# Three steps of products a bank: a 64x64 own half, 32x32 crossing and 32x32 halo products on disjoint tiles, with eight accumulating banks and the later halos by way of DRAM

## The chip, the cores and the metric

The kernel runs on the 8 cores of one Trainium2 chip, one image of the batch on each, with the same weights and constants everywhere and nothing exchanged between cores. The metric is the device time in microseconds of the slowest core. The trace shown here is that of core 4, the slowest of the profiled execution. TensorE is called PE below, VectorE DVE, ScalarE ACT, GpSimd POOL, SyncE SP.

## What is computed

Four layers follow each other on an image of 32 channels of 384x384 in fp32. Each layer normalises by group (16 groups of two channels) and adds a 3x3 convolution of the normalised image to the image. Layers 0, 2 and 3 of the reference are depthwise convolutions with taps that a small network makes from the channel means; layer 1 is a dense 32-to-32 convolution of signs:

```
x = x + _L0_conv_ref(_gn(x), L0_conv_w1, L0_conv_b1, L0_conv_w2, L0_conv_b2)
x = x + _L1_conv_ref(_gn(x), L1_conv_W)              # signs of _gn(x), signs of W
x = x + _L2_conv_ref(_gn(x), L2_conv_w1, L2_conv_b1, L2_conv_w2, L2_conv_b2)
x = x + _L3_conv_ref(_gn(x), L3_conv_w1, L3_conv_b1, L3_conv_w2, L3_conv_b2)

# inside L0, L2, L3:
pooled = x.mean(axis=(2, 3)); hdn = relu(pooled @ w1 + b1)
kernels = (hdn @ w2 + b2).reshape(b, NK, K, K)
out = lax.conv_general_dilated(xg, wgt, ..., feature_group_count=b * NK)   # one 3x3 filter per channel
```

The change touches the three depthwise layers, which the program calls d = 0, 1, 2 (the reference's L0, L2, L3). The dense layer stands between d = 0 and d = 1.

## The kernel before, in words

**Layout.** The image is interleaved over the 128 partitions: a partition holds one residue of the row number modulo 8 and of the column number modulo 16 (16 x 8 = 128), and 48 x 24 = 1152 values of each of the 32 channels. So a neighbour in the image is another partition at the same place, except at the seam, where row 8 follows row 7 (a shift by 24 values) and column 16 follows column 15 (a shift by one value). The partitions fall into four blocks of 32; a block holds two of the eight row residues.

**Products.** With weights that are zero except near the diagonal, a 3x3 convolution is a matrix product over partitions. An accumulator bank in PSUM holds 384 of the 1152 values of one channel (a third) for all 128 partitions; a layer has 96 banks, taken in 8 rounds of 4 channels (12 banks). A block of outputs needs its own block of inputs and the two blocks beside it, so each bank takes, for each of four input blocks, three fp32 products on 32x32 tiles of the array (`center_products`, through `tile_product`, L1054, read from `y` and written `acc<-y,arena` in the profile). What crosses a column seam comes from halo lines, copies of image lines shifted by one value that lie in the arena beside lines of constants, on another four 32x32 products (`halo_products`, `acc<-arena` in the profile). That is 16 products a bank. One row strip of the array (32 input partitions) works on one bank at a time, and the four strips on four different banks: in a step of the schedule each strip q does the three centre products of its bank or the four halo products. Five steps serve four banks:

```
for step in range(5 * (LAYER_BANKS // 4) + 3):
    for q in range(BLOCKS):
        m, kind = divmod(step - q, 5)      # kind < 4: center_products, else halo_products
```

PE waits by semaphore for the strip before (`rows_done`) in each bank. Six of the eight banks accumulate; banks 6 and 7 hold small sums, the taps and two tables.

**Weights.** DVE builds the weights of a round from the taps (`center_weights` L786, L794, `halo_weights` L803, L810), a round ahead of PE. **Evictions.** Pairs of banks are copied from PSUM to `y`, alternately by ACT (L646) and DVE (L896, L899), in d = 1 by ACT alone. In d = 1 DVE takes statistics of what was written (L906, L912); in d = 0 ACT also turns pairs of channels into signs (L657), with a mean that PE sums over partitions with 16 small 32x32 products a round (`sign_sums`, L1119), and POOL sends the signs to DRAM (L461). In d = 2 SP stores the result (L486).

**Halo copies.** `copy_halos` (L410) copies the halo lines straight to the arena, from DRAM in d = 0 and from `y` in d = 1, 2, half of them issued by SP, half by POOL. Six sets are copied: for d = 0 and d = 1 rounds 0-1 and rounds 2-7, for d = 2 two halves. POOL then zeroes two strips of each set (`mend`, L576) and PE's first halo product of a set waits for that (`halos_done`). SP also loads the input (L480), the lines of constants (L494, twice 16 copies) and the signs back (L472). Before each layer `layer_taps` (L1025 to L1050) makes the taps on PE; its `turn_over` products (L1025) only keep PE busy.

## Time and profile before

| | us |
|---|---|
| median of the 3 runs | 702.68 |
| lowest, highest | 702.14, 712.68 |
| the profiled execution's own time | 700.36 |
| its span on core 4, from the first to the last instruction | 698.3 |
| spans of the eight cores | 689.9 to 698.3 |
| d = 0: first product to the last eviction | 92.7 to 238.8 |
| signs and the dense layer | 238.8 to 380.8 |
| d = 1: first halo product to the last statistics | 406.7 to 542.9 |
| d = 2: first product to the last product | 555.3 to 691.0 |

Times in the trace are microseconds from the span's start. An fp32 product appears in the trace as two MATMUL records (two passes), each with its own LDWEIGHTS record (engine PEld): the 4608 products of the three depthwise layers are the 9216 records of L1054. The ends of MATMUL records are modelled; their starts are what is read here. PEclk is the granted clock of PE as a share of 2.4 GHz.

### The profile page before, as it was taken

To read this page: it belongs to the slowest core of one execution; us is meant where nothing else is said; L and a number is where in the kernel's file an instruction comes from. 1 tells how busy PE (TensorE), PEld (TensorE's weight loads), DVE (VectorE), ACT (ScalarE), POOL (GpSimd) and SP (SyncE) were. 2 spreads that over 40 slices of the span, in tenths; PEclk is the share of its full clock that TensorE was granted. 3 is DMA by queue.
4 is the path that set the end of the run, shared out by engine and by line. 5 is a ranking of instruction groups with operands and counts; after the bars stand their busy time and mean duration, and the time that the engine had idled before them with its cause. 6 is when DMAs were issued, how large, how long until landed. Compare 5 with 4: busy or idle time off the path is not lost.

```text
span 698.3 us, 24187 instructions; the slowest of 8 cores (689.9 to 698.3 us)
## 1 busy us (share of the span) xinstructions
PE 524.0 (75%) x10984; PEld 235.2 (34%) x10984; DVE 321.1 (46%) x881; ACT 229.3 (33%) x447; POOL 154.8 (22%) x171
## 2 busy tenths in 40 slices
PE   0000699999999724676465879999999999999995
PEld 0000444444344312443233523333333533333331
DVE  4532672222222100878899755555554653322221
ACT  3454501444424611366566012322232011111110
POOL 9500101000000001466668802004100410000000
PEclk9999989999979866889796879999999699999998
DMA  8997720111611439999911631004100414443434
GB/s 249 276 305 257 226 86 12 40 39 40 67 41 43 57 44 130 120 127 122 118 40 27 95 117 45 3 3 58 33 3 3 67 48 161 158 158 148 159 146 146
DMA packets 49213, 70.11 MB, mean 100 GB/s; under 512 B 33939, under 2 KB 37398, under 8 KB 48726
## 3 DMA queue, kind: packets, MB, share of 16 engines
q1 hardware_dynamic: 40640, 52.71, 31.3%
q0 software_dynamic: 7456, 15.04, 9.7%
q8 instruction: 86, 1.41, 0.9%
q10 hardware_dynamic: 1014, 0.82, 0.4%
q14 instruction: 17, 0.14, 0.1%
HBM read 32.53 MB, written 23.99 MB: 81 GB/s over the span
## 4 chain that ended last, share of the span: by engine, by line
PE 64%; DMA 13%; SPq 13%; DVE 4%; issue 3%; ACT 2%; POOL 1%; ACTq 0%; DVEq 0%
PE acc L1054 58%; SPq L480 7%; DMA arena<-signs 6%; SPq L410 4%; PE acc L1169 3%; DMA signs<-arena 3%; SPq L494 2%; DMA arena<-arena 2%; PE acc L1025 2%; DMA y<-x 1%; DVE shared L945 1%; DMA arena<-y 1%; DVE arena L961 1%; DVE y L975 1%; POOL arena L456 1%
## 5 line engine op out<-in xcount | busy, mean ns | idle before, releaser
L1054 PE MATMUL acc<-y,arena 32*32 32x384 f32 (+1 forms) x6912 | 397.5, 500 | 0.9 <-DVE arena L794 0.8
L1054 PE MATMUL acc<-arena 32*32 32x384 f32 x2304 | 250.6, 503 | 19.3 <-PE acc L1054 8.5
L646 ACT ACTIVATE y<-acc 128x768 f32<-128x768 f32 x96 | 77.8, 810 | 326.4 <-PE acc L1054 326.4
L1054 PEld LDWEIGHTS acc<-y,arena 32*32 32x32 f32 x6912 | 138.0, 104 | 97.3 <-ACT y L646 30.2
L1025 PE MATMUL acc<-b_sb,cst 128*128 128x288 f32 x126 | 47.1, 535 | 89.3 <-DMA y<-x 73.9
L1169 PE MATMUL acc<-arena,wd 128*32 128x384 fp8e4 (+2 forms) x1344 | 61.8, 349 | 51.7 <-DMA arena<-arena 46.6
L1054 PEld LDWEIGHTS acc<-arena 32*32 32x32 f32 x2304 | 45.1, 103 | 163.4 <-PE acc L1054 135.7
L906 DVE BATCH_NORM_STATS2 shared<-y 128x6 f32<-128x384 f32 x96 | 48.9, 551 | 65.1 <-ACT y L646 65.1
L896 DVE TENSOR_SCALAR_CACHE_REDUCE y<-acc 128x768 f32<-128x768 f32 x24 | 23.0, 957 | 96.2 <-PE acc L1054 96.2
L1025 PEld LDWEIGHTS acc<-b_sb,cst 128*128 128x128 f32 x126 | 31.2, 257 | 102.1 <-issue 79.7
L899 DVE COPY y<-acc 128x768 f32<-128x768 f32 x24 | 23.0, 957 | 87.8 <-PE acc L1054 87.8
L1169 PEld LDWEIGHTS acc<-arena,wd 128*32 128x32 fp8e4 x1344 | 37.4, 107 | 76.3 <-DMA arena<-arena 48.2
L600 POOL TENSOR_TENSOR y<-arena,y 128x1536 f32<-128x1536 f16 x18 | 57.2, 3210 | 10.5 <-DVE arena L961 10.4
L710 ACT ACTIVATE arena<-acc 128x768 f16<-128x768 f32 x48 | 36.2, 814 | 70.5 <-PE acc L1169 37.8
L961 DVE STREAM_TRANSPOSE arena<-arena 128x1536 f32<-128x1536 f32 x12 | 34.4, 2865 | 44.6 <-ACT arena L710 44.6
L410 POOL DMA_DIRECT2D arena<-y x64 | 35.0, 556 | 88.7 <-ACT y L646 88.1
L945 DVE BATCH_NORM_STATS2 shared<-y 128x6 f32<-128x192 f32 x156 | 41.6, 344 | 10.3 <-POOL y L600 9.7
L657 ACT ACTIVATE arena<-y,neg_mean 128x1152 fp8e4<-128x1152 f32 (+2 forms) x36 | 39.2, 1142 | 0.6 <-DMA signs<-arena 0.2
L827 DVE BATCH_NORM_STATS2 shared<-y 128x6 f32<-128x384 f32 x45 | 22.0, 545 | 34.2 <-DMA y<-x 34.1
L461 POOL DMA_DIRECT2D signs<-arena x14 | 7.7, 548 | 124.2 <-ACT arena L657 124.2
L576 POOL TENSOR_SCALAR arena<-arena,cst 128x96 f32<-128x96 f32 (+2 forms) x12 | 15.7, 1391 | 72.5 <-DMA arena<-y 52.0
L634 ACT ACTIVATE arena<-y 128x1152 f32<-128x1152 f32 x15 | 17.4, 1162 | 28.4 <-DMA y<-x 28.4
(83 smaller groups left out, 303.5 us busy)
## 6 DMA issues: line engine op xcount, KB each, us to landing
y<-x SPq DMA_DIRECT2D x60, 288.0 KB, 13.5
out<-y SPq DMA_DIRECT2D x56, 288.0 KB, 3.2
arena<-signs SPq DMA_DIRECT2D x10, 500.0 KB, 11.7
arena<-arena POOLq DMA_DIRECT2D x12, 375.0 KB, 4.8
signs<-arena POOLq DMA_DIRECT2D x14, 312.5 KB, 2.6
out<-y SPq DMA_DIRECT2D x24, 96.0 KB, 2.0
arena<-consts SPq DMA_DIRECT2D x8, 216.0 KB
arena<-arena POOLq DMA_DIRECT2D x12, 124.2 KB, 5.3
```

The source lines that it names most:

```text
L410: eng.dma_start(halo[line:line + (count - 1) * line_step + 1:line_step, first:end, to:to + size], of[source:source + (count - 1) * step + ...
L480: sp.dma_start(y_in(0)[s:P:BLOCKS, chans, cols], x.rearrange("p c g w -> p c (g w)")[SUBS * s:SUBS * (s + 1), chans, cols])\
L600: nc.gpsimd.tensor_tensor(to, add, to, ALU.add).then_inc(pool_added, 1)
L646: nc.scalar.activation(to, of, ACT.Identity, accum_out=sums[:, g, k:k + 1] if d == 0 else None)\
L657: last = nc.scalar.activation(to, of, ACT.Sign, bias=neg_mean[:, g:g + 1], saturate=False)
L710: nc.scalar.activation(to.rearrange("p (b x) n -> p b x n", b=2), acc[:, 2 * t:2 * t + 2, 0:KN].rearrange("p b (x n) -> p b x n", n=HN), A ...
L906: last = nc.vector.bn_stats(pair_stats[:, c // 2 % 2, odd, k, :], y_out(1)[:, c + odd, k * KN:(k + 1) * KN])
L945: last = nc.vector.bn_stats(dense_stats[:, c, w, :], y[:, c, w * WN:(w + 1) * WN])
L961: nc.vector.transpose(d_in_pairs[n % D_SLOTS], d_stage_pairs).then_inc(d_turned, 1)
L1025: nc.tensor.matmul(acc[:, 0, 0:C * TAPS], ones, b2_sb[:], start=True, stop=True)
L1054: return nc.tensor.matmul(acc[SUBS * col:SUBS * (col + 1), n % BANKS, cols], weights, moving, tile_position=(SUBS * row, SUBS * col), **flags)
L1169: last = nc.tensor.matmul(acc[SUBS * i:SUBS * (i + 1), t, done * HN:(done + count) * HN], wd[:, dx + 1, a], source, start=dx == 0, stop=dx ...
```

## The change

The products of a bank are dealt out in three steps instead of five quarters of a step of strips. The four 32x32 blocks of weights that stay inside the upper or the lower half of the partitions become two 64x64 products (`own_half`). The four that lead from one half to the other (block 0 to 3, 1 to 2, 2 to 1, 3 to 0) are four 32x32 products (`other_half`). Four 32x32 halo products follow (`halo_products`), each on the one tile of its output column that the other two kinds leave free. That is 10 products a bank. In a step of the schedule PE issues the own half of bank n, the crossing products of bank n-1 and the halo products of bank n-2; together they name each of the 16 tiles once. All four strips of one kind now write the same bank, to different partitions. All eight banks accumulate; the tables and taps move to SBUF, and `sign_sums` is one 128x128 product a round into spare columns of a bank.

So that a halo product serves a single output block, each channel has eight halo lines for each output block (32 instead of 20 lines a channel, rows at the blocks' edges twice); a slot of the ring holds three channels' lines and eight lines of constants, 12 slots serve a layer, and the ring has 8 slots. In d = 0 they are read from the input in three sets. In d = 1 and 2 SP first writes shifted lines from `y` to DRAM (`write_edges`, 8 copies) and then reads them back once per output block (`read_halos`, 12 copies a set, 8 for the last set of a layer). POOL no longer issues these copies. The lines of constants are written 4 copies at a time, for all eight slots at once.

```diff
-BANKS = 6
-ROWS = (1, 2, 3, 0)
+BANKS = 8
+OUTPUTS = ((0, 1, 3), (0, 1, 2), (2, 3, 1), (2, 3, 0))
+HALO_BLOCK = (2, 3, 0, 1)
...
-SETS = [(0, 0, 2), (0, 2, ROUNDS), (1, 0, 2), (1, 2, ROUNDS), (2, 0, ROUNDS // 2), (2, ROUNDS // 2, ROUNDS)]
+SETS = [(0, 0, 4, None), (0, 4, 8, None), (0, 8, 12, (0, 3)),
+        (1, 0, 2, None), (1, 2, 8, None), (1, 8, 12, (1, 3)),
+        (2, 0, 4, (1, 6)), (2, 4, 8, (1, ROUNDS)), (2, 8, 12, (2, 3))]
+EDGES = [(1, 0, 6), (1, 6, C), (2, 0, 12), (2, 12, 24), (2, 24, C)]
...
+            sp.wait_ge(edges_clear, 64)
+            write_edges(sp, 0, edges_out)
+            later_halos(3)
+            write_edges(sp, 1, edges_out)
+            later_halos(4)
+            later_halos(5)
+            write_edges(sp, 2, edges_out)
...
+                weights = w_center[n // ROUND_BANKS % W_CHUNKS][:, c % ROUND_CH, 0:HALF]
+                for half in range(2):
+                    blocks = slice(2 * half, 2 * half + 2)
+                    product(n, blocks, blocks, weights, y_in(d)[:, c, k * KN:(k + 1) * KN], start=True, stop=False)\
+                        .then_inc(own_done, 1)
...
+                pe.wait_ge(own_done, 2 * (d * LAYER_BANKS + n + 1))
+                weights = w_center[n // ROUND_BANKS % W_CHUNKS][:, c % ROUND_CH, HALF:HALF + SUBS]
...
+                    product(n, slice(block, block + 1), slice(to, to + 1), weights,
+                            y_in(d)[:, c, first + cols.start + move:first + cols.stop + move],
+                            cols=cols, start=False, stop=False).then_inc(cross_done, 1)
...
+                pe.wait_ge(cross_done, BLOCKS * (d * LAYER_BANKS + n + 1))
+                for to in range(BLOCKS):
+                    block = HALO_BLOCK[to]
+                    product(n, slice(block, block + 1), slice(to, to + 1),
+                            w_halo[n // ROUND_BANKS % W_CHUNKS][:, c % ROUND_CH],
+                            halo[:, ring(d, place(c)[0]), k * KN:(k + 1) * KN], start=False, stop=True)\
...
+                nc.tensor.matmul(acc[:, bank, KN:KN + 2 * THIRDS], ones,
+                                 sums[:, 2 * r:2 * r + 2, :].rearrange("p w k -> p (w k)"),
...
+                for step in range(LAYER_BANKS + 2):
+                    if step < LAYER_BANKS:
+                        own_half(d, step)
+                    if 1 <= step <= LAYER_BANKS:
+                        other_half(d, step - 1)
+                    if step >= 2:
+                        n = step - 2
+                        if d == 0 and n >= ROUND_BANKS and n % ROUND_BANKS == 2 * SUMS_AT:
+                            sign_sums(n // ROUND_BANKS - 1, n % BANKS)
+                        halo_products(d, n)
```

On PE, inside round 0 of d = 0, the program issued before (`rows_done1` is the semaphore of strip 1, `x5` five alike in a row):

```order
L1054 MATMUL acc<-y,arena 32x384 [waits rows_done1]
L1054 MATMUL acc<-y,arena 32x384 x2
L1054 MATMUL acc<-arena 32x384 [waits rows_done0]
L1054 MATMUL acc<-arena 32x384 x3
L1054 MATMUL acc<-y,arena 32x384 [waits rows_done3]
L1054 MATMUL acc<-y,arena 32x384 x2
```

and issues now, at the same place:

```order
L1134 MATMUL acc<-y,arena 64x384 x2
L1134 MATMUL acc<-y,arena 32x384 [waits own_done]
L1134 MATMUL acc<-y,arena 32x384 x3
L1134 MATMUL acc<-arena 32x384 [waits cross_done]
L1134 MATMUL acc<-arena 32x384 x3
L1134 MATMUL acc<-y,arena 64x384 [waits acc_free0]
L1134 MATMUL acc<-y,arena 64x384
```

The step is two products of 64 rows, four of 32 rows from `y` and four from the arena, and each kind waits only for the kind before it, of a bank that was issued one step earlier.

On SP, between the dense layer and d = 1, the first halo set was copied from `y` directly, with its own lines of constants ahead:

```order
L494 DMA arena<-consts 4x2x1152
L494 DMA arena<-consts 8x2x1152
L410 DMA arena<-y 4x2x1151 [waits pool_added,dve_added]
L410 DMA arena<-y 4x2x1151 x3
L410 DMA arena<-y 1x2x1127
L410 DMA arena<-y 1x2x1129 x2
L410 DMA arena<-y 1x2x1127
```

Now the lines go to DRAM and come back, the second set behind the first on the same queue (`edges1` is the DRAM copy for d = 1, `edges_out0` the landing of its first part):

```order
L543 DMA arena<-consts 8x8x1152 x3
L443 DMA edges1<-y 4x6x1151 [waits edges_clear,pool_added,dve_added]
L443 DMA edges1<-y 4x6x1151
L447 DMA edges1<-y 6x1x1127
L451 DMA edges1<-y 6x1x1129
...
L463 DMA arena<-edges1 8x2x1152 [waits edges_out0]
L463 DMA arena<-edges1 8x2x1152 x11
L443 DMA edges1<-y 4x26x1151 x2
...
L463 DMA arena<-edges1 8x6x1152 [waits edges_out1]
L463 DMA arena<-edges1 8x6x1152 x11
```

The first set is now behind 8 writes and a landing, and the second (channel 6 on) behind a second pair of these.

## Rows read from the trace of the kernel before

**Rows 1.** The page: busy time of each engine, and the chain that ended last.

```profile
PE 524.0 (75%) x10984; PEld 235.2 (34%) x10984; DVE 321.1 (46%) x881; ACT 229.3 (33%) x447; POOL 154.8 (22%) x171
PE 64%; DMA 13%; SPq 13%; DVE 4%; issue 3%; ACT 2%; POOL 1%; ACTq 0%; DVEq 0%
PE acc L1054 58%; SPq L480 7%; DMA arena<-signs 6%; SPq L410 4%; PE acc L1169 3%; DMA signs<-arena 3%; SPq L494 2%; DMA arena<-arena 2%; PE acc L1025 2%; DMA y<-x 1%; DVE shared L945 1%; DMA arena<-y 1%; DVE arena L961 1%; DVE y L975 1%; POOL arena L456 1%
```

**Rows 2.** Stretches: from:to, length, busy us (instructions) per engine, PEclk, DMA share, GB/s.

```profile
0.00:77.60 77.60, 3.72 (x9) 2.79 (x10) 32.74 (x81) 37.63 (x57) 26.11 (x38) 1.00 0.94 276
92.70:238.80 146.10, 138.73 (x3304) 59.88 (x3304) 46.31 (x148) 57.55 (x104) 11.07 (x16) 0.96 0.21 44
154.07:170.99 16.92, 16.51 (x419) 7.43 (x419) 5.18 (x17) 7.83 (x14) 1.08 (x2) 1.00 0.11 42
448.53:465.12 16.59, 16.11 (x385) 5.97 (x385) 8.97 (x27) 4.86 (x7) 0.00 (x0) 1.00 0.02 3
406.70:542.90 136.20, 130.30 (x3013) 47.89 (x3013) 68.88 (x197) 38.89 (x48) 15.05 (x20) 0.96 0.13 31
555.30:691.00 135.70, 130.71 (x3073) 47.97 (x3072) 45.12 (x120) 19.45 (x24) 2.61 (x2) 1.00 0.36 139
608.99:625.58 16.59, 16.11 (x385) 6.00 (x386) 5.16 (x14) 2.43 (x3) 0.00 (x0) 1.00 0.37 145
691.00:698.30 7.30, 0.00 (x0) 0.00 (x0) 0.96 (x1) 0.00 (x0) 0.00 (x0) 0.54 0.37 136
```

**Rows 3.** Timeline of PE in d = 1: start, length, what, count.

```profile
448.53 0.53 PE L1054 MATMUL acc<-arena 32*32 32x384 f32 x4
448.56 0.57 PE L1054 MATMUL acc<-y,arena 32*32 32x384 f32 x9
448.88 0.50 PE L1054 MATMUL acc<-arena 32*32 32x384 f32 x4
448.91 1.11 PE L1054 MATMUL acc<-y,arena 32*32 32x384 f32 x15
449.93 0.53 PE L1054 MATMUL acc<-arena 32*32 32x384 f32 x4
```

**Rows 4.** Timeline of PE in the taps of d = 1 and d = 2.

```profile
392.18 1.32 PE L1045 MATMUL acc<-b_sb,cst 32*128 32x288 f32 x2
393.43 1.33 PE L1025 MATMUL acc<-b_sb,cst 128*128 128x288 f32 x2
...
551.43 3.89 PE L1025 MATMUL acc<-b_sb,cst 128*128 128x288 f32 x8
555.25 0.52 PE L1054 MATMUL acc<-y,arena 32*32 32x384 f32 x3
```

**Rows 5.** Groups of the page: ACT in d = 0, idle time of ACT before evictions.

```profile
L646 ACT ACTIVATE y<-acc 128x768 f32<-128x768 f32 x96 | 77.8, 810 | 326.4 <-PE acc L1054 326.4
L657 ACT ACTIVATE arena<-y,neg_mean 128x1152 fp8e4<-128x1152 f32 (+2 forms) x36 | 39.2, 1142 | 0.6 <-DMA signs<-arena 0.2
```

**Rows 6.** Timelines of SP and POOL around the start of d = 1.

```profile
377.59 5.73 SPq L494 DMA_DIRECT2D arena<-consts  x8
383.42 17.89 SPq L410 DMA_DIRECT2D arena<-y  x16
405.09 1.50 POOL L576 TENSOR_SCALAR arena<-arena,cst 128x96 f32<-128x96 f32 x2 [6.68 <-DMA arena<-y]
406.69 0.86 PE L1054 MATMUL acc<-arena 32*32 32x384 f32 x4 [3.80 <-POOL arena L576]
427.99 3.72 POOL L576 TENSOR_SCALAR arena<-arena,cst 128x288 f32<-128x288 f32 x2 [21.40 <-DMA arena<-y]
```

**Rows 7.** Timeline of SP in d = 0, and the page's issues: KB each, us to landing.

```profile
83.48 11.21 SPq L410 DMA_DIRECT2D arena<-x  x16
...
out<-y SPq DMA_DIRECT2D x56, 288.0 KB, 3.2
```

More of the change, by code:

```diff
@@ new lines, in halo_lines, with const_lines @@
+def halo_lines(c):
+    return {2 * k + side: (2 * c - 1 + k, S if side else -1) for side in range(2) for k in range(ROW_LINES)}
+def const_lines(c):
+    patch = np.indices((G, WS))
+    left, right = patch[1] == 0, patch[1] == WS - 1
+    out = np.indices((2, S))
+    first, last = out[1] == 0, out[1] == S - 1
+    tap = np.indices((3, 3))
+    lines = [(np.ones((G, WS)), np.ones((2, S)), -np.ones((3, 3))),
+             (left, first, tap[1] == 0), (right, last, tap[1] == 2)]
+    if c in (0, BLOCKS - 1):
+        edge, outputs, taps = (patch[0] == 0, out[0] == 0, tap[0] == 0) if c == 0 else \
+            (patch[0] == G - 1, out[0] == 1, tap[0] == 2)
+        lines += [(edge, outputs, taps),
+                  (edge & left, outputs & first, -1.0 * (taps & (tap[1] == 0))),
+                  (edge & right, outputs & last, -1.0 * (taps & (tap[1] == 2)))]
+    return lines
@@ new lines, in shape_constants @@
+    for c in range(BLOCKS):
+        for line, (y, x) in halo_lines(c).items():
+            ty = np.zeros((3, 2), np.float32)
+            near = np.zeros((2, S), np.float32)
+            for b in range(2):
+                dy = y - 2 * c - b
+                if abs(dy) <= 1:
+                    ty[dy + 1, b] = 1.0
+                    near[b] = np.abs(np.arange(S) - x) <= 1
+            for u in range(SLOT_CH):
+                p = SUBS * HALO_BLOCK[c] + CHANNEL_LINES * u + line
+                cst[p, C_MASKS + M_HALO:C_MASKS + M_HALO_TX] = ty.reshape(-1)
+                cst[p, C_MASKS + M_HALO_TX:C_MASKS + M_CONST] = columns(x)
+                phases = np.zeros((2, PHASES, S), np.float32)
+                phases[:, u::SLOT_CH] = near[:, None]
+                cst[p, near_at:near_at + phases.size] = phases.reshape(-1)
+                cst[p, C_INSIDE:C_INSIDE + 2] = x >= 0, x < S
+        for k, (values, outputs, coefficients) in enumerate(const_lines(c)):
+            p = SUBS * HALO_BLOCK[c] + CONST_LINE + k
@@ new lines, in write_edges @@
+        def write_edges(eng, number, done):
+            d, first, end = EDGES[number]
+            for side in range(2):
+                source, step = (0, 1) if side else (2 * S - 2, -1)
+                to, start, size = (0, 1, N - 1) if side else (1, 0, N - 1)
+                for a in range(2):
+                    eng.dma_start(edges[d - 1][2 * (1 + a) + side:2 * (R + 1):4, first:end, to:to + size],
+                                  y_in(d)[source + a:P:SUBS, first:end, start:start + size])\
+                        .then_inc(done[number], 16)
+                move = WS - step
+                eng.dma_start(edges[d - 1][side:side + 1, first:end, move:N],
+                              y_in(d)[P - SUBS + source + 1:P - SUBS + source + 2, first:end, 0:N - move])\
+                    .then_inc(done[number], 16)
+                move = WS + step
+                eng.dma_start(edges[d - 1][2 * (R + 1) + side:2 * (R + 1) + side + 1, first:end, 0:N - move],
+                              y_in(d)[source:source + 1, first:end, move:N]).then_inc(done[number], 16)
@@ new lines, in read_halos @@
+        def read_halos(eng, number, done):
+            d, first, end, _ = SETS[number]
+            at = ring(d, first)
+            for u in range(SLOT_CH if first < FULL_SLOTS else 2):
+                chans = slice(SLOT_CH * first + u, SLOT_CH * end, SLOT_CH) if first < FULL_SLOTS else \
+                    slice(LATE_CH + ROUND_CH * u, LATE_CH + ROUND_CH * (u + 1))
+                for c in range(BLOCKS):
+                    line = SUBS * HALO_BLOCK[c] + CHANNEL_LINES * u
+                    eng.dma_start(halo[line:line + CHANNEL_LINES, at:at + end - first],
+                                  edges[d - 1][4 * c:4 * c + CHANNEL_LINES, chans]).then_inc(done[number], 16)
@@ L1049, in layer_taps @@
                     pe.wait_ge(w2_in, 16 * d)
[L1050 removed]
+                nc.tensor.matmul(ps_taps, hidden, w2_sb[:, 0:C * TAPS], start=False, stop=True).then_inc(taps_ready, 1)
                 turn_over(4)
[L1053 to L1055 removed]
```

484 lines of the change are left out of this document (223 added, 261 removed).

## The prediction, as it was put down before the changed kernel ran

> **What bounds the kernel now.** I read the page's chain first, then the stretches, then PE's timeline. The page says that PE is busy for 75% of the span and that the chain that ended last runs through the products of L1054 for 58% of it [rows 1]: the three depthwise layers are what a change of the products can move. The stretches [rows 2] give 146.1 us to d = 0, 136.2 to d = 1 and 135.7 to d = 2, and one round of 12 banks takes 16.59 us in d = 1 and d = 2 and 16.92 in d = 0, with PE busy in 16.1 of 16.6. That is 16.59 / 12 = 1.383 us a bank. The other engines have room: in a round DVE is busy for 8.97 us in d = 1, ACT for 7.83 in d = 0, and ACT stands idle for 326 us ahead of its evictions [rows 2, 5]. These three numbers are the floors that come next if PE gets faster.
>
> PE's timeline [rows 3] shows what 1.383 us are made of. At 448.53 thirteen first passes start together (4 halo, 9 centre) on disjoint tiles of one mode, in a stretch of 0.03 us between the kinds; at 448.88 their second passes start, 0.35 later; the next halo group comes at 449.93. A pass of 384 columns thus occupies its tile for 0.32 to 0.35 us, a product for about 0.67, and a step of strips takes 1.40 here, because PE waits for the strip before: 5 steps for 4 banks at 1.383 a bank are 1.106 a step.
>
> **The change, part by part.** *Products.* 16 products a bank become 10, and what counts is the length of a step. If the three kinds overlap as the thirteen do, a step is bounded below by the tile: 0.35 + 0.32 = 0.67 us, since the next bank's own half needs the same tiles. It is bounded above by the chain inside a bank: the crossing products of a bank wait for its own half of the step before. From a group's start to the start of what waits for it I take half of the 1.40 us between 448.53 and 449.93, in which two such groups follow each other, plus a margin for the semaphore: 0.75. I take 0.70, between the two, nearer to the tile, since each wait looks back a whole step. That makes 8.4 us a round.
>
> *d = 0.* ACT's floor is 7.83 us a round and DVE's 5.18 [rows 2], so PE at 8.4 still leads, narrowly. `sign_sums` becomes one 128x128 product; it needs all tiles, so the overlap stops once a round: bounded by nothing below and by one chain of a bank above, 0.75; I take 0.8 with its own pass. The sum is 8.4 + 7 x 9.2 = 72.8, and 3.5 for the last steps, evictions and sums: 76.3 for 146.1, **-69.8**.
>
> *d = 1.* DVE leads here: 8.97 us busy a round [rows 2], with six waits for ACT a round of about 0.1, 9.6. Before that the halos come late. Now SP and POOL issue 16 copies each; SP's 16 take 17.89 us (1.12 each) here and 11.21 (0.70) in d = 0 [rows 6, 7]; I take 0.9. The chain to the first halo product is, from the end of the dense layer at 380.8: 8 writes 7.2, landing 3.5 (nearest: the stores' 3.2 [rows 7]), 12 reads 10.8, landing 3.5, POOL's two strips 1.5 [rows 6]: 407.3 for 406.7, **+1** (by 0.70 a copy 403, by 1.12 411). That set ends at channel 5. The second goes behind it on SP: 8 writes from 402.3, whose 2.4 MB land at about 413.5 at the 276 GB/s of the load [rows 2], 12 reads of 2.7 MB until 428, POOL 3.7 [rows 6]: 432. PE reaches channel 6 at bank 14, 407.3 + 14 x 0.70 = 417, and stands for 15 us (9 to 22 between the two prices of a copy). Queued behind it are the evictions, so ACT and DVE stand too. Then 82 banks at 9.6 a round are 65.6: 9.8 + 15 + 65.6 + 1.5 for the last statistics = 91.9 for 136.2, **-44.3**. The third set is read in the three rounds behind this and is hidden by them.
>
> *d = 2.* Eight rounds at 8.4 and 1.5 for the last banks are 68.7. The first two halo sets are written and read during the last rounds of d = 1 and the first of d = 2: SP needs about 23 us for 8 writes and 12 reads after d = 1, its second set is wanted 12.4 + 25 us after it. The stores of SP queue behind these. One round's stores are 2.36 MB; in a whole round the queue moved 145 GB/s at a DMA share of 0.37 [rows 2], so 392 GB/s at a full share, 6.0 us: under 8.4, and a backlog of a round or two is worked off slowly. I add 3. The sum is 71.7 for 135.7, **-64**.
>
> *The load.* The input fills the DMA engines (share 0.94, 276 GB/s) until 77.6 [rows 2]. Ahead of its last part now come constants for 8 slots in place of 2 (+0.74 MB), a first halo set of 12 channels with 32 lines each instead of 8 with 20 (SP's half +0.52 MB), and POOL's halves (+0.30): 1.56 MB at 276 GB/s, **+5.6**.
>
> *What costs nothing.* POOL's zeroing of the DRAM strips: POOL is busy for 26.1 of the first 77.6 us [rows 2] and waits for the load after that. Scaling all channels' taps before the first centre weights adds 0.3 us and loses a reduction. The tail of 7.3 us [rows 2] and the dense layer stay.
>
> **The sum.** 5.6 - 69.8 + 1 - 44.3 - 64 = -171.5, against the profiled execution's 700.36: 528.9. That execution lies 2.3 below the median of 702.68, so **531**. The case's own range: with the second halo set in time and the step at 0.67, 512; with a step of 0.83, 10 us more of halo waits and 10 more of stores, 590.
>
> **Rivals.** *The array is handed over between the two tile sizes.* The trace mixes no sizes on disjoint tiles. It does show a change of shape on shared ones [rows 4]: same shape, eight passes of 288 columns in 555.25 - 551.43 = 3.82 us, 0.48 each, at the half clock; around the product of 32 rows and 128 columns (392.18 to 393.43) two passes take 1.25 in place of 0.96. So one change costs about 0.29 us at the half clock, and between 0.15 and that at the full. If every change waits until the array is empty, a step is two phases one behind the other, own half and then the other eight, each 0.67 and 0.07 for emptying: 1.49 us. The waits for the bank before cost nothing then, but the step is longer than the 1.383 it replaces: 98 x 1.49 = 146 a layer for 133, three times +13, with +5.6 load, +1, a halo wait of 7 in d = 1 and 3 for the sums: 700.4 + 55.6 = 756, and **758** against the median. It decides from a step of 1.32 us on, where 288 banks x 0.06 eat up the 17 us of other costs. The page "TensorEngine Tiling (Array Packing)" of the Trainium skill, section "Key Properties", says just this: changing the tiling mode, as against the tile, drains the engine. By that rule this rival holds in every step. The trace agrees where the shapes share tiles (+0.29) and does not show whether it holds where they don't.
>
> For overlap speak the thirteen products with four output strips, different banks and different moving data on one row strip, side by side [rows 3]; against it speaks the 0.29, and that LDWEIGHTS of the other shape does not run ahead. I give overlap **0.58** and this rival **0.28**.
>
> *The phases follow each other, but without a price for the change* (the sizes share row strips and queue for them): a step of 1.34 us, 131 a layer for 133, the same other costs: **716**, within 2%; **0.06**.
>
> *Overlap in part*, a step near 1.0 us (waits across the three kinds that only line up every other step): rounds of 12, a halo wait of 11 in d = 1: 105 for d = 0, 108 for d = 1, 100 for d = 2, so 700.4 - 41 - 28 - 36 + 6.6 = 602, and **604** against the median; **0.08**. The page on tiling also asks for different banks per row strip (its "Gotcha 1"); here all strips of a kind write one bank on different partitions. If those queued up, two phases would be the least of it, and it counts with the first rival.
>
> **How the numbers follow.** Faster by over 2% are overlap and overlap in part, 0.66; within 2% (about what a measurement of this kernel can tell from no change) 0.06; slower by over 2% 0.28. Cases of both signs hold the chance, so the range runs from the first's low end, 512, to just above the first rival's value, 760, which leaves out some 0.15 to 0.2: its upper half and the mishaps of the others. The likeliest case alone has 512 to 590.
>
> **What the profile will show.** Overlap: in d = 2, 64-row, 32-row and halo passes that start within a fraction of a microsecond of each other, rounds of 8 to 9 us and, in d = 1, DVE busy for over 90%. The hand-over: own-half passes that start only where the 32-row ones have ended, rounds near 18 us. The halo price: a wait of PE for POOL's strips about 10 us into d = 1, of 9 to 22 us. The load: d = 0 starts near 98. What would make the prediction wrong is above all a step over 1.3 us; after that a DVE or store floor higher than the busy times say, and a lower granted clock with all tiles at work, of which rows before show nothing at full clock.

## The result: 883 us in place of 704

| | before | changed |
|---|---|---|
| median of 4 runs each, us | 704.07 | 883.10 |
| lowest, highest | 702.14, 712.68 | 880.41, 888.33 |
| profiled execution: own time, span of the slowest core | 700.36, 698.3 | 888.33, 886.5 |

The ratio is 1.256 (95% interval 1.248 to 1.265). Some executions of any kernel run in a slower state with a lower granted clock, so the ratios compare the others alone: one of the kernel before (712.68) is such a one, and of `four_steps` below all but that of 749.31 us, its profiled one among them. The forecast was 531, the range 512 to 760: the changed kernel is slower than anything that the prediction allowed for.

The page of the changed kernel (core 2), to be read beside [rows 1]: busy time of each engine, then the chain by engine. In the rows further down L1134 holds the products, L531 the load, L443 to L451 the writes of halo lines to DRAM, L463 their reads, L429 the halo copies of d = 0, L645 POOL's strips.

```profile
PE 594.3 (67%) x7288; PEld 186.3 (21%) x7288; DVE 322.6 (36%) x845; ACT 227.6 (26%) x447; POOL 140.0 (16%) x133
PE 54%; DMA 22%; SPq 14%; DVE 4%; POOL 3%; issue 2%; ACT 1%; DVEq 0%; ACTq 0%
```

PE has a third fewer MATMUL records (7288 for 10984) and is busy for 70 us more, and DMA's share of the chain went from 13% to 22%. So two things went wrong. The stretches, as in [rows 2] (from:to, length, busy us of each engine, PEclk, DMA share, GB/s):

```profile
0.00:113.40 113.40, 0.00 (x0) 0.00 (x0) 31.02 (x76) 33.66 (x51) 28.89 (x42) 1.00 0.88 205
131.90:293.00 161.10, 161.08 (x1930) 39.33 (x1934) 46.38 (x134) 53.24 (x101) 21.32 (x33) 1.00 0.19 41
162.08:182.30 20.22, 20.22 (x246) 4.90 (x250) 5.19 (x17) 7.59 (x14) 1.22 (x2) 1.00 0.09 34
293.00:441.80 148.80, 74.05 (x1395) 46.40 (x1391) 87.56 (x163) 68.74 (x186) 69.73 (x43) 0.75 0.63 85
441.80:571.20 129.40, 47.19 (x363) 18.85 (x361) 33.40 (x126) 10.83 (x32) 5.22 (x4) 0.65 0.42 60
571.20:720.00 148.80, 141.62 (x1642) 35.49 (x1642) 63.82 (x189) 33.49 (x42) 2.60 (x2) 0.96 0.23 36
727.30:880.00 152.70, 152.57 (x1892) 35.69 (x1892) 39.29 (x95) 19.47 (x24) 5.20 (x4) 0.99 0.42 138
518.00:567.00 49.00, 0.00 (x0) 0.00 (x0) 0.00 (x0) 0.00 (x0) 0.00 (x0) 0.50 0.48 54
```

Against before, in the same order:

| part | before | changed | difference |
|---|---|---|---|
| until the first product of d = 0 | 92.7 | 131.9 | +39.2 |
| d = 0 | 146.1 | 161.1 | +15.0 |
| signs and dense layer | 142.0 | 148.8 | +6.8 |
| from there to the second halo set of d = 1 (before: to its first halo product) | 25.9 | 129.4 | +103.5 |
| rest of d = 1 (before: all of it) | 136.2 | 148.8 | +12.6 |
| gap, d = 2, tail | 155.4 | 166.5 | +11.1 |

They add up to 188.2, the difference of the spans. A round of d = 0 takes 20.22 us where 8.4 to 9.2 were forecast. PE's timeline inside d = 2 (start, us, operation, tile, shape, count) shows what a step is:

```profile
799.90 1.32 PE L1134 MATMUL acc<-y,arena 64*64 64x384 f32 x8
800.72 0.53 PE L1134 MATMUL acc<-arena 32*32 32x384 f32 x4
801.02 0.52 PE L1134 MATMUL acc<-y,arena 32*32 32x360 f32 x4
801.07 0.50 PE L1134 MATMUL acc<-arena 32*32 32x384 f32 x4
801.50 1.32 PE L1134 MATMUL acc<-y,arena 64*64 64x384 f32 x8
```

The halo products' second passes (801.07) are 0.35 us behind the first (800.72), as in [rows 3], and the crossing products lie beside them. (The x8 row holds the own half's four records and the crossing products' first four.) But the own half comes 1.60 us after the last one, and nothing of the eight 32-row products lies beside it. The weight loads of the same stretch (PEld) show the same border:

```profile
799.90 0.20 PEld L1134 LDWEIGHTS acc<-y,arena 64*64 64x64 f32 x4 [0.62 <-issue]
800.70 0.12 PEld L1134 LDWEIGHTS acc<-y,arena 32*32 32x32 f32 x4 [0.60 <-issue]
```

The weights of both passes of a kind are loaded together when its phase starts, and none of the other size before that.

The halos of d = 1. POOL's strips, with what POOL waited for, and SP's part in the load:

```profile
484.18 1.50 POOL L645 TENSOR_SCALAR arena<-arena,cst 128x96 f32<-128x96 f32 x2 [42.42 <-DMA arena<-edges]
567.45 3.72 POOL L645 TENSOR_SCALAR arena<-arena,cst 128x288 f32<-128x288 f32 x2 [81.77 <-DMA arena<-edges]
```

```profile
57.12 29.54 SPq L429 DMA_DIRECT2D arena<-x  x16
86.70 26.65 SPq L531 DMA_DIRECT2D y<-x  x24
```

The first set was forecast for 407.3 - 380.8 = 26.5 us behind the dense layer and came 44.0 behind it (485.78); the second was forecast for 51 and came 129 behind it. PE's waits in this stretch (line, releaser, us in total, times, longest; "issue" is the wait for the first set):

```profile
PE acc L1134 <- POOL arena L645: 59.4, 1, 59.4
PE acc L1134 <- issue: 20.1, 1, 20.1
```

For 49 us of the first one PE did nothing and the DMA engines moved 54 GB/s (last row of the stretches). In the load, SP's 16 halo copies took 29.5 us; such a set of 16 took 11.21 in [rows 7].

### The profile page after: what moved, and what is told of

It is laid out like the page before. It is cut to its first block, busy times and chain, and to the rows that moved or that the text cites. A ratio compares the mean times of both kernels' runs of the same rounds, so it can differ in the third digit from the quotient of the medians.

```text
span 886.5 us, 16772 instructions; the slowest of 8 cores (873.8 to 886.5 us)
## 1 busy us (share of the span) xinstructions
PE 594.3 (67%) x7288; PEld 186.3 (21%) x7288; DVE 322.6 (36%) x845; ACT 227.6 (26%) x447; POOL 140.0 (16%) x133
## 4 chain that ended last, share of the span: by engine, by line
PE 54%; DMA 22%; SPq 14%; DVE 4%; POOL 3%; issue 2%; ACT 1%; DVEq 0%; ACTq 0%
PE acc L1134 51%; SPq L531 6%; DMA edges<-y 6%; DMA arena<-edges 5%; DMA arena<-signs 4%; SPq L429 3%; DMA signs<-arena 3%; PE acc L1241 3%; DMA y<-x 2%; DMA arena<-arena 2%; POOL y L681 2%; SPq L443 1%; SPq L543 1%; SPq L463 1%; DVE shared L1022 1%
## 5 line engine op out<-in xcount | busy, mean ns | idle before, releaser
L1134 PE MATMUL acc<-y,arena 32*32 32x384 f32 (+2 forms) x3456 | 467.1, 502 | 3.4 <-DVE arena L880 3.3
L1134 PE MATMUL acc<-arena 32*32 32x384 f32 x2304 | 248.9, 501 | 86.2 <-POOL arena L645 59.4
L1134 PEld LDWEIGHTS acc<-y,arena 32*32 32x32 f32 (+1 forms) x3456 | 101.6, 113 | 361.9 <-issue 354.9
L1102 PE MATMUL acc<-b_sb,cst 128*128 128x288 f32 x126 | 42.4, 494 | 130.0 <-DMA y<-x 115.2
L645 POOL TENSOR_SCALAR arena<-arena,cst 128x192 f32<-128x192 f32 (+2 forms) x18 | 24.2, 1434 | 365.1 <-DMA arena<-edges 357.3
L1134 PEld LDWEIGHTS acc<-arena 32*32 32x32 f32 x2304 | 44.4, 103 | 91.5 <-POOL arena L645 60.1
L1102 PEld LDWEIGHTS acc<-b_sb,cst 128*128 128x128 f32 x126 | 28.6, 234 | 140.9 <-issue 119.2
L745 ACT ACTIVATE arena<-y,neg_mean 128x1152 fp8e4<-128x1152 f32 (+2 forms) x36 | 39.2, 1144 | 4.1 <-DMA signs<-arena 3.6
L429 POOL DMA_DIRECT2D arena<-x x48 | 25.9, 544 | 15.7 <-DMA edges<-arena 14.3
## 6 DMA issues: line engine op xcount, KB each, us to landing
arena<-signs SPq DMA_DIRECT2D x10, 500.0 KB, 11.2
```

Source lines behind the costliest of these rows:

```text
L429: eng.dma_start(halo[line:line + CHANNEL_LINES * (count - 1) + 1:CHANNEL_LINES, at:at + end - first, to:to + size], x.rearrange("p c g w - ...
L745: last = nc.scalar.activation(to, of, ACT.Sign, bias=neg_mean[:, g:g + 1], saturate=False)
L1102: nc.tensor.matmul(acc[:, 0, 0:C * TAPS], ones, b2_sb[:], start=True, stop=True)
L1134: return nc.tensor.matmul(acc[to:SUBS * outs.stop, n % BANKS, cols], weights[at:SUBS * ins.stop], moving[at:SUBS * ins.stop], tile_positio ...
```

## The experiments

Theory A: a change of tile size empties the array. Its rival B: the chain of waits inside a bank sets the step. For the transfers, C: the narrow halo copies themselves cost both stalls; D: something else does.

**All products 32x32** (`four_steps`). Four passes a bank in place of three.

```diff
-                for half in range(2):
-                    blocks = slice(2 * half, 2 * half + 2)
-                    product(n, blocks, blocks, weights, ...)
+                for block in range(BLOCKS):
+                    product(n, at, at, inner(c, n, block), ...)      # own quarter
...
+            def pair_half(d, n):
+                pe.wait_ge(own_done, BLOCKS * (d * LAYER_BANKS + n + 1))
+                for block in range(BLOCKS):
+                    to = block ^ 1
+                    product(n, slice(block, block + 1), slice(to, to + 1), inner(c, n, to), ...)
```

> The changed kernel with the own half's 64x64 product cut into two passes of four 32x32 products (each quarter's own channels, then its neighbour's in the same half), so that every product of the phase is 32x32 and the tile size never changes; four passes a bank in place of three, a semaphore more, output as before. Theory A (each change of tile size empties the array, and two changes stand in each bank's step): the step falls from 1.6 us to between 0.7 us (the passes of four stages overlap on disjoint quadrants) and 1.3 us, a round of twelve banks from 20.2 us to 8.4 to 16 us, and the whole from 883 to 600 to 760 us, the waits for the load and the halos of d = 1 staying as they are. Theory B (the step is set by the chain of semaphores from pass to pass, or by row strips that two passes share, not by the size): with a pass more the step stays at 1.6 us or grows to 2.1 us, the whole is 880 to 1030 us.

Measured: 749.31 us, near the upper end of the span given, with six more products a bank (the other three executions took 766.07 to 771.42). That is still slower than the kernel before, 707.94 beside it. From its trace only a stretch at the full clock and transfer rates are read. The stretch 148 to 160:

```profile
148.00:160.00 12.00, 12.00 (x432) 10.29 (x420) 5.44 (x18) 3.51 (x11) 0.00 (x0) 1.00 0.07 18
```

432 records are 13.5 banks of 32: 0.89 us a bank, for 1.60. Four waits a bank instead of three, and a shorter step: B falls. The four products of a kind write one bank on four groups of partitions here as well, so that is no reason for queueing either.

**All products 64x64** (`all_64`).

```diff
-                for block in range(BLOCKS):
-                    product(n, slice(block, block + 1), slice(to, to + 1), weights, ...)   # 32x32
+                for half in range(2):
+                    product(n, slice(2 * half, 2 * half + 2), slice(2 - 2 * half, 4 - 2 * half), weights, ...)
```

> The changed kernel with the crossing and halo products (the 32x32 ones) replaced by one pass of two 64x64 products off the diagonal, so that the phase holds 64x64 products alone, two passes a bank; the halo contribution is left out of the sum and the crossing one is another matrix, and the waits for halos are kept. Theory A (size changes empty the array): the step is two passes of about 0.33 to 0.37 us beside each other or behind each other, 0.4 to 0.75 us a bank, a round of twelve 5 to 9 us. Theory B (the semaphore chain sets it): one hand-over fewer of three, so the step is about two thirds of 1.6, 1.07 us, a round 13 us.

Measured: 689.0 us, one run. PE's timeline between the sums of two rounds:

```profile
157.28 0.39 PE L1184 MATMUL acc<-sums,cst 128*128 128x6 f32 x2
157.60 8.19 PE L1134 MATMUL acc<-y,arena 64*64 64x384 f32 x96
165.71 0.39 PE L1184 MATMUL acc<-sums,cst 128*128 128x6 f32 x2
```

A round takes 8.43 us (165.71 - 157.28), 0.70 a bank: the 8.4 forecast for the change, but reached only with one size.

**Only the 64x64 product of one half, only the 32x32 products of the other** (`own_apart`): rows and columns of the two sizes are disjoint.

```diff
-                for half in range(2):
-                    blocks = slice(2 * half, 2 * half + 2)
+                blocks = slice(0, 2)
...
-                for block in range(BLOCKS):
+                for block in (2, 3):
```

> The changed kernel with the 64x64 product on partitions 0 to 63 alone, and the 32x32 products on partitions 64 to 127 alone (two crossing, then two halo products); the other half of each is left out. The 64x64 and the 32x32 products then share neither rows nor columns of the array. Theory A (a change of tile size empties the whole array): the step stays near 1.6 us, since the two changes a step stay. Theory A' (only a strip of rows that both sizes use is handed over, the rest runs on): the 64x64 product runs beside the others and the step is two 32-row passes, about 0.7 us.

The crossing products that are left go to their own block here, which keeps their columns away from those of the 64x64 product. Measured: 1092.45 us, one run. PE was granted the half clock from 140 to 400, that is in nearly all of d = 0 (133.5 to 414.7). A step in it, and the stretch of two steps:

```profile
165.34 2.32 PE L1134 MATMUL acc<-y,arena 64*64 64x384 f32 x4
166.82 0.85 PE L1134 MATMUL acc<-arena 32*32 32x384 f32 x2
167.44 0.85 PE L1134 MATMUL acc<-y,arena 32*32 32x384 f32 x2
168.24 2.32 PE L1134 MATMUL acc<-y,arena 64*64 64x384 f32 x4
...
162.44:168.24 5.80, 5.80 (x25) 0.95 (x21) 0.00 (x0) 0.90 (x2) 0.00 (x0) 0.50 0.10 25
```

The same step of the changed kernel, behind its halo wait where it had the half clock too:

```profile
487.21 2.34 PE L1134 MATMUL acc<-y,arena 64*64 64x384 f32 x8
490.14 2.17 PE L1134 MATMUL acc<-y,arena 64*64 64x384 f32 x8
...
486.00:490.00 4.00, 4.00 (x28) 0.51 (x20) 0.00 (x0) 0.00 (x0) 0.00 (x0) 0.50 0.34 89
```

2.90 and 2.93 us at the same clock. Half the work is gone and no row or column is shared, and the step is the same. So it is the whole array that is handed over: A, not A'. The half clock was expected by neither theory and makes the run's own time of no use here.

**Phases over two banks** (`two_banks`): half as many changes.

```diff
-                for step in range(LAYER_BANKS + 2):
-                    if step < LAYER_BANKS:
-                        own_half(d, step)
+                for step in range(0, LAYER_BANKS + 4, 2):
+                    if step < LAYER_BANKS:
+                        own_half(d, step)
+                        own_half(d, step + 1)
```

> The changed kernel with its phases grouped over two banks: own halves of two banks, then crossing products of two banks, then halo products of two banks. Same products and the same output, half as many changes of tile size. Theory A (each change of tile size waits until the array is empty, and costs its drain of about 0.13 us above the 0.67 us of a phase): two banks take 4 x 0.67 + 2 x 0.13 = 2.9 us in place of 3.2, a round of d = 0 falls from 20.2 to about 17.6 us. Theory B (the chain of semaphores between the kinds sets the step): each wait then looks back over twice as much work, and a round falls to 12 us or less. If the change itself cost nothing and only the products of the two kinds could not overlap, a round would be 16.1 us.

Measured: 853.19 us, one run. Two own halves follow each other after 2.91 us:

```profile
171.55 1.96 PE L1134 MATMUL acc<-y,arena 64*64 64x384 f32 x12
...
174.46 1.96 PE L1134 MATMUL acc<-y,arena 64*64 64x384 f32 x12
...
166.90 0.39 PE L1195 MATMUL acc<-sums,cst 128*128 128x6 f32 x2
186.14 0.39 PE L1195 MATMUL acc<-sums,cst 128*128 128x6 f32 x2
```

2 x 1.60 - 2.91 = 0.29 us for two changes less: 0.14 us a change, and the four phases in it are (2.91 - 0.29) / 4 = 0.66 each, the tile time. That holds if a step is made of such phases and changes alone; what part of the 0.14 us is the emptying and what part the first weight load can't be told apart here. A's 2.9 for two banks held; the round (19.24 us) did not fall to 17.6. Once a round the sums' full-size product parts the crossing from the halo products, which then follow each other, and from own half to own half it takes 4.60 us (183.28 to 187.88); the expectation left that out.

**No halo transfer at all** (`no_copies`): the bodies of the three copying functions are left out, and with them the waits for the copies and POOL's zeroing of the DRAM strips.

> The changed kernel without any halo transfer: input halos, edge writes and halo reads are left out (the halo contribution is wrong), the mending and all products stay. Theory C (the narrow halo transfers on the DMA rings cost the two long stalls): the products of d = 0 start at about 98 us in place of 131.9, the wait ahead of d = 1 falls from 129 us to 15 to 30 us, the step stays 1.6 us, the whole is 883 - 34 - 100 to 110 = 735 to 750 us. Rival D (the stalls come from the mending, the constants, or from waiting for the evictions of the last rounds): both stalls keep more than half of their length, the whole is above 800 us.

Measured: 756.8 us, one run. The first product of d = 0 starts at 101.3, and d = 0 in it:

```profile
101.00:261.00 160.00, 159.69 (x1914) 38.93 (x1918) 45.58 (x135) 52.73 (x100) 9.90 (x15) 1.00 0.16 33
```

The step is unchanged (160 us a layer) and both stalls are gone: C, though the whole lies 7 us above the 735 to 750 given. The halo copies, with the zeroing that goes ahead of them, cost 886.5 - 755.0 = 131.5 us of the span, 30.6 of them ahead of d = 0. The other 8.6 of the +39.2 stay, with the constants for eight slots.

**Halo lines three partitions apart** (`four_spread`, on `four_steps`).

```diff
-                p = SUBS * HALO_BLOCK[c] + CHANNEL_LINES * u + line
+                p = SUBS * HALO_BLOCK[c] + SLOT_CH * line + u
...
-                    eng.dma_start(halo[line:line + CHANNEL_LINES, at:at + end - first],
+                    eng.dma_start(halo[line:line + CONST_LINE - u:SLOT_CH, at:at + end - first],
```

> The 32x32-only kernel with the eight halo lines of a channel laid three partitions apart in the arena in place of side by side (the three channels of a slot interleaved); the DRAM reads have the same bytes and number, but each now lands on 22 partitions' width instead of 8 next to each other. Theory E (the read of eight neighbouring partitions is limited by where it lands: 54 GB/s at a DMA share of 0.48): the reads ahead of channel 6 of d = 1 take 20 to 25 us in place of 45, and the wait for them falls from 73 us to about 50. Theory F (it is limited by the DMA engines that such a copy gets, a share of 0.48 of them): 54 GB/s and 73 us stay.

Measured: 718.38 us, one run. The reads ahead of channel 6 of d = 1, first in `four_steps`, then here:

```profile
467.00:516.00 49.00, 0.00 (x0) 0.00 (x0) 0.00 (x0) 0.00 (x0) 0.00 (x0) 0.50 0.48 54
```

```profile
475.00:499.00 24.00, 0.00 (x0) 0.00 (x0) 0.00 (x0) 0.00 (x0) 0.00 (x0) 0.50 0.43 111
```

The same copies from the same queue, at a lower share of the engines, move twice as much: E. Where a copy lands sets its rate. The wait for them fell from 72.7 to 53.1 us, for the 50 expected. The price came elsewhere: with the lines interleaved, each copy of d = 0 lands on three neighbouring partitions, and d = 0 started at 146.9 in place of 137.4.

**No halo transfers, 32x32 only** (`four_no_copies`), the floor of that version.

> The 32x32-only kernel of four passes a bank, without any halo transfer (the halo contribution is left out of the computation). It shows what the products cost when no halo is waited for. Expected if the two costs are independent (Theory C): d = 0 starts at about 101 us, each depthwise layer takes 85 to 106 us, in all 101 + 106 + 5 + 139 + 90 + 12 + 95 = 550 us. If the step of 0.7 to 0.85 us was seen only because PE caught up behind halo waits (rival), the layers take 115 us and more each and the whole is above 600 us.

Measured: 591.06 us, one run. The three layers:

```profile
98.35:204.00 105.65, 97.83 (x3087) 72.52 (x3086) 44.23 (x134) 53.13 (x103) 9.80 (x15) 0.96 0.22 48
369.60:460.40 90.80, 90.35 (x3072) 70.03 (x3072) 73.36 (x208) 37.89 (x47) 10.44 (x8) 1.00 0.03 6
473.20:576.00 102.80, 94.72 (x3072) 68.51 (x3072) 44.69 (x111) 19.47 (x24) 3.07 (x2) 1.00 0.44 170
```

The layers fall within the 85 to 106 expected; the whole is 41 us above the 550. About half of that is the stretch from d = 0 to d = 1, 165.6 us for the 144 put in, and the 13 us behind the last product are not in the sum at all. In d = 1 a bank takes 0.95 us, where nothing but PE is full.

**All halo transfers by POOL** (`four_pool`, on `four_spread`).

```diff
-            copy_input_halos(sp, ...) / write_edges(sp, ...) / read_halos(sp, ...)
+            copy_input_halos(pool, ...) / write_edges(pool, ...) / read_halos(pool, ...)
-SETS = [(0, 0, 4, None), (0, 4, 8, None), ...
+SETS = [(0, 0, 2, None), (0, 2, 4, None), (0, 4, 8, None), ...
```

> The 32x32-only kernel with interleaved lines and with every halo transfer and the lines of constants issued by POOL in place of SP; in d = 0 only the lines of the first six channels are copied beside the load, the rest behind it. Theory F (each narrow copy issued by SP gets the same few DMA engines, and POOL's copies are dealt out over all of them): during the wait ahead of d = 1 the rate rises from 54 to 70 GB/s to over 120, the wait falls to 30 to 45 us in all, d = 0 starts at 100 to 108 us, and the whole is 560 to 610 us. Rival G (the trip over DRAM or the copies' shape sets the rate whoever issues them): the rates stay at 54 to 70 GB/s and the whole is 690 to 740 us.

Measured: 688.42 us, 0.975 of before (0.969 to 0.981): below it, though whether by 2% stays unclear, and far off the 560 to 610 expected. While its writes of d = 1 were on the way:

```profile
390.00:401.00 11.00, 11.00 (x50) 6.64 (x54) 7.33 (x33) 0.23 (x1) 0.99 (x2) 0.57 1.02 72
```

These copies, issued by POOL, hold all engines (1.02) and move no more than 72 GB/s; the reads behind them (412 to 429) moved 94, for 111 when SP issued them. F falls as the explanation: more engines are not more bytes.

**Small pieces first, d = 0 by way of DRAM too** (`four_best`); **then lines and constants four partitions apart** (`four_wide`).

```diff
-                p = SUBS * HALO_BLOCK[c] + SLOT_CH * line + u
+                p = SUBS * HALO_BLOCK[c] + BLOCKS * line + u
...
-            p = SUBS * HALO_BLOCK[c] + CONST_LINE + k
+            p = SUBS * HALO_BLOCK[c] + BLOCKS * k + SLOT_CH
```

> The 32x32-only kernel with all halo transfers issued by POOL, interleaved lines, smaller pieces issued in the order in which they are wanted, and in d = 0 the lines taken from the input to DRAM and back as in the later layers (so that no copy lands on three neighbouring partitions). If what a transfer waits for is the group of neighbouring partitions that it touches (the write side reads the image from four partitions a copy, 55 to 72 GB/s; the read side now lands on 22), then the write and the read of a small first set take 5 + 8 us in place of 23 + 25: PE's wait ahead of d = 1 falls from 28 to under 5 us and the next from 10 to under 5, d = 0 starts at about 105 in place of 114.7, and the whole is 610 to 650 us. If the order of the pieces is not what costs (rival: the DRAM trip has a fixed price, or PE's stalls come from instruction fetch behind these transfers), it stays at 670 to 690.

> The version before this one (32x32 products alone, all halo transfers by POOL, DRAM trip in all three layers) with one change of layout: the lines of a channel and the lines of constants lie four partitions apart, so that each copy of eight lines, the constants too, is spread over the 32 partitions of its block. Theory E (a copy goes as fast as the groups of four partitions that it touches let it, about 27 GB/s a group, and while it is held up the load and PE's instruction fetches stand behind it): the stretch of the load in which 82 to 113 GB/s were moved for 30 us goes, d = 0 starts at 105 to 112 in place of 126, PE's waits for instructions fall from 67 to under 40 us, and the whole is 635 to 665 us. Rival (the number of copies and packets costs, not where they land): no more than 5 us change, 680 us.

Measured: `four_best` 685.58 us, ratio 0.974 (0.971 to 0.977): it lies where its rival had it (670 to 690). PE's wait for the first halos of d = 1 fell from 27.7 to 2.6 us, but d = 0 started at 126.1, and behind the first halos PE stood still for 7.7, 11.2 and 3.8 us that no halo ended (below), so the whole fell by 3 us only. `four_wide` 649.36 us, ratio 0.923 (0.918 to 0.927), the best of the study and within its 635 to 665, with d = 0 from 110.7 on. The middle of the load, `four_best` and `four_wide`:

```profile
42.00:84.00 42.00, 0.00 (x0) 0.00 (x0) 5.75 (x14) 8.41 (x13) 6.42 (x12) 1.00 1.01 133
```

```profile
42.00:84.00 42.00, 0.00 (x0) 0.00 (x0) 10.30 (x24) 15.62 (x24) 9.41 (x18) 1.00 1.00 252
```

Both hold every DMA engine; 133 GB/s became 252. I read this as copies that land narrow, hold their engines while they wait and make the load behind them wait along. It is not shown apart from a second difference: the constants, eight neighbouring partitions a copy in `four_best`, are also issued 23 us later in `four_wide`, behind the zeroing of the DRAM strips.

**Reads by SP, writes by POOL** (`four_mixed`, on `four_wide`).

> The same layout, with the work of d = 1 and d = 2 divided: SP issues the first write and all reads, POOL the other writes and the constants. Copies issued by SP use eight or four of the DMA engines and leave the others free. If PE's waits for instructions come from POOL's copies holding all 16 DMA engines, they fall further, to under 25 us, and the first halos come some 3 us earlier: 615 to 645 us. If they come from halo traffic as such, this and the kernel beside it are within 5 us of each other.

Measured: 656.33 us, 0.929 (0.925 to 0.933), outside the 615 to 645 and 7 us above `four_wide`. PE's idle time without a releaser, for `before`, `four_no_copies`, `four_best`, `four_wide` and `four_mixed` (line, releaser, us in total, times, longest):

```profile
PE acc L1054 <- issue: 1.3, 1, 1.3
```

```profile
PE acc L1133 <- issue: 13.5, 14, 6.5
```

```profile
PE acc L1116 <- issue: 67.4, 29, 11.2
```

```profile
PE acc L1116 <- issue: 46.3, 31, 7.6
```

```profile
PE acc L1125 <- issue: 51.7, 24, 25.4
```

These totals hold waits for the first halos of a layer, which the profile files here. In `four_mixed` that is its longest:

```profile
424.50 0.86 PE L1125 MATMUL acc<-arena 32*32 32x384 f32 x4 [25.39 <-issue]
```

Without them the idle time is 64.8 us in `four_best`, 44.3 in `four_wide`, 26.3 in `four_mixed` and 43.3 in `four_pool`; in `four_steps` and `four_spread`, where SP issued the copies of d = 1 and 2, it is 35.5 and 17.5. So it did fall from `four_wide` to `four_mixed`, to 26.3 for the under 25 of the first theory. The whole didn't gain, since PE's wait for the first halos grew from 2.0 to 25.4 us in place of shrinking by 3: SP took 23.8 us to issue the eight copies of its write (376.01 to 399.83).

What PE waits for in the rest can be read in `four_best`. Two of its stops in d = 1, and POOL's strips for the second set of halos:

```profile
425.18 0.84 PE L1116 MATMUL acc<-y,arena 32*32 32x384 f32 x1 [7.66 <-issue]
441.62 0.75 PE L1116 MATMUL acc<-y,arena 32*32 32x360 f32 x1 [11.16 <-issue]
444.98 1.49 POOL L599 TENSOR_SCALAR arena<-arena,cst 128x96 f32<-128x96 f32 x2 [9.79 <-DMA arena<-edges]
```

The strips come behind both stops, so no halo ended them. But in each of them one packet of the DMA queue for instructions (16 KB) landed, at 423.4 and 440.3, and PE ran on 1.8 and 1.3 us later, for 127 and 128 MATMUL records, each with its weight load, until it stopped again for the next packet. Of the 65.7 us in which PE stood still for more than 0.5 us ahead of L1116 in this trace, 62.5 ended 1.2 to 1.8 us behind such a packet. So this idle time is late instruction fetch. That the packets are late because halo copies hold the DMA engines is argued from its growth with them (13.5 us without halo copies), not shown.

**Strips issued in reverse order** (`before_reversed`, on the kernel before).

```diff
-                    for q in range(BLOCKS):
+                    for q in reversed(range(BLOCKS)):
```

> The kernel before, with the four strips of a step issued in the reverse order (strip 3 first, strip 0 last), nothing else. If its step of 1.106 us comes from the latency from a strip's products to those of the next strip a step later (theory H), the distance in issue order falls from five quarters of a step to three quarters, so the step grows, to about 1.25 to 1.4 us and the whole by 3 x 15 to 3 x 30 us, to 745 to 795. If the step is set by the tile time or by the number of instructions (rival), the whole stays within 2% of 704.

Measured: 707.83 us, one run, within 1% of the 704.35 beside it. The rival stands, and theory H falls: the step of 1.106 us of the kernel before doesn't follow the distance between a strip and the next. Why it is above the 0.89 of `four_steps`, with as many products, stays open.

## Why the prediction was wrong

- **The step, 0.70: wrong.** This is the step of the argument that failed. I took thirteen products of one size side by side for evidence on two sizes. The runs show 1.60: two phases of 0.66 and two changes of 0.14. By an estimate from the steps (0.90 us more in 206 of them, 0.80 in the 82 that DVE was to set) that is some 250 of the 359 us between the forecast 528.9 and the profiled 888.33. The hand-over rival had the mechanism, and the rule of the Trainium skill that stood beside it ("TensorEngine Tiling (Array Packing)", section "Key Properties") agrees with every step looked at, also where the tiles are disjoint. Its size was short: 1.49 with 0.07 a change, the lower bound of its own row (half of 0.29) being 0.145, which is what was measured. I had the number and halved it again.
- **d = 0, -69.8: +15.0.** 96 x 1.60 is 153, the sums are the rest of 161. The sums were taken as hidden but for 0.8; they cost about 1.1 a round.
- **The first halo set of d = 1, +1: +18.** It came 44.0 us behind the dense layer instead of 26.5. Issue was not the term: eight writes took 5.3 us, faster than the 7.2 put in. Their landing was, put at 3.5 us from a store that spans the partitions: SP issued the first read at 468.27, 21.1 us after its last write.
- **The wait for the second set, 15 us: 59.** I gave the 2.4 MB of the writes 11 us, by the load's 276 GB/s, and the 2.7 MB of the reads 14.5. They moved at 54 to 70 GB/s. I took the rate of a load over all partitions for copies that touch four or eight. The trace of before shows copies of such lines at work around the start of d = 1, among others, at 99 GB/s in all:

```profile
383.00:430.00 47.00, 40.69 (x578) 19.47 (x585) 29.28 (x119) 8.18 (x19) 18.91 (x33) 0.82 0.45 99
```

  At that rate the 5.1 MB take 51 us from 402.3 on, and with POOL's 3.7 the set is there at 457: the wait would have been put at 40, still 19 short.
- **The load, +5.6: +39.2.** The volume was right and the rate wrong, in the same way.
- **d = 1 after the wait, d = 2:** forecast with DVE or PE at 8.4 to 9.6 a round; the step decides both (19 us a round, ACT and DVE have room). Stores hid, as forecast.
- **The signs and the dense layer, 0: +6.8.** Not explained. `no_copies` keeps a part of it: from the last product of d = 0 to the end of the dense layer it is about 146 us there, 148 in the changed kernel, 144 before.
- **The range.** Its upper end was the rival's value. The rival took over the forecast's terms for the transfers, so the case in which both fail, which is the one that came, lay outside.

That `no_copies` came out at 756.8, near the 758 of the rival, is mostly chance: its step is 0.11 us longer a bank than the rival's, 32 us in all, and it pays nothing for halos.

## What to carry over

Keep one tile size in a phase of TensorE, or change it rarely: each change cost 0.14 us here, and it took away all overlap between the sizes, which was worth far more. Look into a wait without a releaser before naming it: here it held halo waits and instruction fetch together. Price a narrow transfer by the partitions it touches, not by its bytes, and ask what stands behind it on the same engines. A rival that shares the forecast's other terms doesn't widen the range where those terms fail.

## What the runs showed of the hardware

- Products of 64x64 and 32x32 did not overlap in any step looked at, even on disjoint rows and columns (a step of 2.90 us at the half clock, 2.93 with shared ones); four 32x32 products on disjoint tiles that write one bank did (0.89 us for 16 products).
- Copies of eight neighbouring partitions moved 54 GB/s; of eight that lie three apart 111; the share of the DMA engines was the same to 0.05.
- With half the tiles of every kind at work (`own_apart`), PE got its low level (0.50, 1.2 GHz) from 140 to 400, though a product was always in flight by the modelled ends (260.00 us busy of 260.00):

```profile
140.00:400.00 260.00, 260.00 (x900) 45.78 (x902) 38.10 (x116) 49.26 (x92) 18.06 (x30) 0.50 0.11 23
```

- PE stood still for instruction packets of 16 KB that landed late: in `four_best` 62.5 of 65.7 us of its longer stops ended 1.2 to 1.8 us behind one. Without the waits for halos, its idle time without a releaser is 1.3 us before, 13.5 without halo copies, 17.5 and 35.5 where SP issued the halo copies of d = 1 and 2, and 43.3 to 64.8 where POOL issued all.
